# One common list of steps replaced by an order of its own for TensorE, ScalarE and VectorE

**Trace summary.** One profiled execution on the slowest core, in us unless ns is written; L12 is line 12 of the kernel. 1 busy time (PEld: TensorE's weight loads), 2 busy tenths in 40 slices (PEclk: granted clock), 3 DMA queues, 4 the chain that ended last, 5 costly groups with the idle time before them and its releaser, 6 DMA issues.

```text
span 233.9 us, 5568 instructions; the slowest of 8 cores (233.2 to 233.9 us)
## 1 busy us (share of the span) xinstructions
PE 184.0 (79%) x1944; PEld 124.5 (53%) x1944; DVE 143.5 (61%) x635; ACT 148.9 (64%) x530; POOL 20.6 (9%) x61
## 2 busy tenths in 40 slices
PE   7799768778887877798789787777799977767871
PEld 4465544455564655465556555445479655435541
DVE  0475785578875896858757765945630687357332
ACT  3079793098874895888677723647459669329740
POOL 8000111001020011000000122100200000000011
PEclk9999999999999999999999999999999999999998
DMA  6999999960000000000000000000000000000000
GB/s 112 307 297 282 339 303 342 353 224 4 0 4 0 3 1 0 3 0 4 0 4 0 3 1 0 4 0 4 0 0 3 0 0 3 1 0 3 1 3 21
DMA packets 3489, 15.38 MB, mean 66 GB/s; under 512 B 512, under 2 KB 2176, under 8 KB 2560
## 3 DMA queue, kind: packets, MB, share of 16 engines
q1 hardware_dynamic: 3456, 14.97, 20.7%
HBM read 14.90 MB, written 0.07 MB: 64 GB/s over the span
## 4 chain that ended last, share of the span: by engine, by line
PE 37%; ACT 29%; DVE 18%; issue 10%; POOL 4%; POOLq 0%; DVEq 0%; ACTq 0%
ACT probs L1151 21%; PE scores L872 7%; ACT probs_t L1163 6%; PE turned L891 6%; PE mixed L911 5%; PE chain_ps L933 4%; DVE probs L1250 3%; PE scores L933 3%; POOL rstd L813 3%; PE turned L823 3%; DVE X L1301 2%; DVE stats L1274 2%; PE scores L1052 2%; PE turned L1054 2%; PE scores L857 2%
## 5 line engine op out<-in xcount | busy, mean ns | idle before, releaser
L1151 ACT ACTIVATE probs<-probs,minus_max 128x256 f32<-128x256 f32 (+1 forms) x176 | 85.3, 487 | 28.2 <-DVE minus_max L1250 28.1
L891 PE MATMUL turned<-ident_in,probs 128*128 128x128 f32 x336 | 47.0, 278 | 6.7 <-ACT probs L1151 6.7
L891 PEld LDWEIGHTS turned<-ident_in,probs 128*128 128x128 f32 x336 | 36.4, 141 | 15.5 <-issue 12.8
L1163 ACT ACTIVATE probs_t<-turned 128x512 f32<-128x512 f32 (+1 forms) x63 | 33.2, 557 | 6.8 <-PE turned L891 6.8
L1151 ACT ACTIVATION_READ_ACCUMULATOR probs<-probs,minus_max 128x1 f32 x176 | 33.2, 188 | 0.0
L1250 DVE CUSTOM_DVE_ANT_0 probs<-scores,bias 128x256 f32<-128x256 f32 x64 | 23.2, 420 | 9.5 <-PE scores L872 9.5
L823 PE MATMUL turned<-filler 128*128 128x384 bf16 x115 | 26.7, 351 | 1.2 <-POOL filler L786 1.2
L1261 DVE COPY probs_t<-turned 128x512 f32<-128x512 f32 (+1 forms) x25 | 16.9, 677 | 9.5 <-PE turned L891 9.4
L809 POOL TENSOR_TENSOR variance<-moments,eps 128x1 f32<-128x1 f32 x21 | 4.1, 196 | 207.9 <-DVE moments L1276 207.9
L911 PE MATMUL mixed<-probs_t,x_values 128*32 128x128 f32 x288 | 14.4, 280 | 8.3 <-ACT probs_t L1163 7.4
L1250 DVE CUSTOM_DVE_ANT_0 probs<-scores,zeros 128x256 f32<-128x256 f32 x48 | 17.3, 420 | 3.4 <-PE scores L872 3.4
(11 more groups left out here) (221 smaller groups left out, 287.5 us busy)
## 6 DMA issues: line engine op xcount, KB each, us to landing
bias<-in_bias SPq DMA_DIRECT2D x4, 2048.0 KB, 28.1
w_l<-in_w_l SPq DMA_DIRECT2D x2, 1024.0 KB, 13.9
rows<-in_rows SPq DMA_DIRECT2D x1, 1728.0 KB, 15.2
rows<-in_rows SPq DMA_DIRECT2D x1, 448.0 KB, 7.3
w_l<-in_w_l SPq DMA_DIRECT2D x1, 384.0 KB, 14.4
w_l<-in_early SPq DMA_DIRECT2D x1, 320.0 KB, 5.2
w_l<-in_early SPq DMA_DIRECT2D x1, 192.0 KB, 3.5
w<-in_w SPq DMA_DIRECT2D x1, 192.0 KB, 16.4
```

The lines of the kernel that those rows point to most:

```text
L891: last = pe.transpose(turned[:, half, q * S + c * P:q * S + (c + 1) * P], probs[gi % 2][:, 2 * half + q, c * P:(c + 1) * P], ident[:, :])
L1151: last = act.activation(out, out, ACT.Exp, bias=minus_max_of(a, s, m, slice(pos, pos + 1)), scale=-1.0, accum_out=sums[s][:, head(a, m, po ...
L1163: act.activation(kept_part(probs_t[gi % 2][:, part * 512:(part + 1) * 512], a, s), kept_part(turned[:, part, :], a, s), ACT.Copy).then_inc ...
```

**Old kernel.**

| what | value |
|---|---|
| time, median of 3 runs | 235.87 us (235.45 to 235.98) |
| the profiled execution's own time | 235.72 us |
| its span on the slowest core (all cores: 233.2 to 233.9) | 233.9 us |
| TensorE busy, matmuls | 184.0 us (79%), x1944 |
| VectorE busy | 143.5 us (61%), x635 |
| ScalarE busy | 148.9 us (64%), x530 |
| GpSimd busy | 20.6 us (9%), x61 |
| granted TensorE clock, mean over the cores | 0.993 to 0.999 |

**Reference program.**

```
energy = jnp.einsum('bhsk,bhtk->bhst', Q, K)          # scores of one head: 256 x 256
score = jax.nn.softmax(energy / jnp.sqrt(...), axis=-1)
out = jnp.einsum('bhst,bhtk->bhsk', score, V)
...
x1 = _layernorm(x + z, ln1_g, ln1_b)                  # then projections, feed-forward, norms
...
def step(s, u_t):                                     # the recurrence of the third layer
    s = jax.nn.silu(s @ A.T) + u_t
    return (s, s)
```

**Patch.**

`Plan` still makes the common list. After that it is cut into pieces for each engine: for ScalarE and VectorE a group's core becomes four single heads, and a keep and a lane step are one piece each; for TensorE scores, turn, values and lane steps are pieces. `taken` then puts each engine's pieces into an order of its own: digit d takes the piece that stands d places behind the first that is left. GpSimd follows the steps of VectorE's order. The waits in the pieces are as before, but VectorE's three waits ahead of a group now stand ahead of its first head. The digits for the fillers are new (148 fillers in the two plans before, 102 after, by the sums of their digits), and their places are now counted along TensorE's order. No computation is changed.

```diff
+def taken(pieces, places):
+
+    left = list(pieces)
+    return [left.pop(COUNTS.index(place)) for place in places.ljust(len(left), "0")]
...
+        self.tensor_order = taken(self.tensor_pieces(), take_tensor)
+        self.scalar_order = taken(self.scalar_pieces(), take_scalar)
+        self.vector_order = taken(self.vector_pieces(), take_vector)
+        self.before, self.between = {}, {}
+        self.place_fillers()
...
+    def tensor_pieces(self):
+
+        for kind, n, m in self.order:
+            if kind in ("scores", "turn", "values") or kind == "step" and n.on_pe:
+                yield kind, n, m
+
+    def scalar_pieces(self):
+
+        for kind, n, m in self.order:
+            if kind == "core":
+                for pos in range(4):
+                    yield "exp", n, m, pos
+            elif kind == "turn":
+                yield "keep", n, m, 0
+                if not self.kept_by_dve[self.base[n] + m]:
+                    yield "keep", n, m, 1
+            elif kind == "step" and (n.on_act or n.norms):
+                yield "step", n, None, None
+
+    def vector_pieces(self):
+
+        for kind, n, m in self.order:
+            if kind == "core":
+                for pos in range(4):
+                    yield "max", n, m, pos
+            elif kind == "turn" and self.kept_by_dve[self.base[n] + m]:
+                yield "keep", n, m, 1
+            elif kind == "step" and not n.on_act:
+                yield "step", n, None, None
...
+TAKE_TENSOR1 = "00010000000002120001011200000001001100000000001000010001001101100000012010111310201101010100111201013111002001110000110000001000001011102101000000000000120001000110003110000101"
+TAKE_SCALAR1 = "0000000004300001110000000021044000040002210111010030220000000000000003020010001000000004400200000200032222200004030004400200030002000002000030000000000050020000200000000030000002000300000021003000111210000200040000000000000000011000007000000003000040000000001"
+TAKE_VECTOR1 = "01000000000000111110302004000104000000111000110200000000000000000600000040000200000000300100020000000000003000044000100020000000010110200100000000400000001001111050300100000110000101111000020111100110001000200101000010000108800004000004000100002002002"
+TAKE_TENSOR3 = "000000000000210010110000000000100011"
+TAKE_SCALAR3 = "0000000040000000210000100000000000030000001000001"
+TAKE_VECTOR3 = "00000111110000000000110000000000000000010111"
...
@@ vector_phase
-                for pos in range(4):
-                    dve.tensor_tensor_reduce(probs[par][:, pos, 0:a.seen(s)], src[:, pos, :], added_to(a, s, m, pos), -1.0, HIGHEST,
-                                             ALU.add, ALU.min, accum_out=minus_max_of(a, s, m, slice(pos, pos + 1)))\
-                        .then_inc(sig["max_ready"], 1)
+                if pos == 0:
+                    dve.wait_ge(sig["scores_ready"], gi + 1)
...
+                dve.tensor_tensor_reduce(probs[par][:, pos, 0:a.seen(s)], src[:, pos, :], added_to(a, s, m, pos), -1.0, HIGHEST,
+                                         ALU.add, ALU.min, accum_out=minus_max_of(a, s, m, slice(pos, pos + 1)))\
+                    .then_inc(sig["max_ready"], 1)
```

More of the change, by code:

```diff
@@ L321, in step, with __init__ @@
         return t
+def taken(pieces, places):
+    left = list(pieces)
+    return [left.pop(COUNTS.index(place)) for place in places.ljust(len(left), "0")]
 class Plan:
-    def __init__(self, jobs, first, behind, fills, pairs, early, kept, fillers):
+    def __init__(self, jobs, first, behind, fills, pairs, early, kept, fillers, take_tensor, take_scalar, take_vector):
         self.jobs = jobs
@@ L393, in __init__, with place_fillers @@
             self.pop(lane)
-        self.at_end = COUNTS.index(next(self.filler_counts, "0"))
+        self.tensor_order = taken(self.tensor_pieces(), take_tensor)
[3 more added lines that the diff above has]
+        self.place_fillers()
+        self.at_end = COUNTS.index(next(self.filler_counts, "0"))
+    def place_fillers(self):
+        turned, mixed, product = False, self.jobs[0][0].layer != "l3", None
+        self.seen = [0] * TILES
+        for at, (kind, n, m) in enumerate(self.tensor_order):
+            bank = None
+            if not turned:
+                bank = TURNED_BANK
+            elif mixed:
+                bank = MIXED_BANK
+            elif product is None or product.k <= self.seen[product.lane]:
+                bank = LANES_BANK
+            self.before[at] = bank, COUNTS.index(next(self.filler_counts, "0")) * (bank is not None)
+            if kind == "turn":
+                self.between[at] = TURNED_BANK2, COUNTS.index(next(self.filler_counts, "0"))
+                turned = True
+            elif kind == "values":
+                turned, mixed = False, m < self.jobs[n][0].groups - 1
+            elif kind == "step":
+                self.waited_for({n.lane: n.after} | n.others)
+                if n.bank == LANES_BANK:
+                    product = n
+            if kind in ("scores", "values") and m == 0:
+                self.waited_for(self.operands(n, 0 if kind == "scores" else 1))
@@ L456, in part @@
         self.clock.core(part, a, s, group, self.ready(a, s) if part == "scores" and m == 0 else 0.0)
-        self.fillers("none" if part == "core" else part, bank, m == a.groups - 1)
+        if part in ("turn", "values"):
+            self.turned = part == "turn"
+        if part == "values":
+            self.mixed = m < a.groups - 1
     def idle_bank(self):
@@ L468, in idle_bank @@
         return free[0] if free else None
[L470 to L481, removed]
     def waited_for(self, steps):
@@ L515, in pop @@
         queue[lane].pop(0)
-        idle, bank = self.idle_bank(), self.bank()
+        bank = self.bank()
         step = Step(name, lane, job, self.counts, bank, self.last_in.get(bank), self.cored)
@@ L529, in pop @@
         self.at[name, lane] = self.clock.step(step, others)
-        self.fillers("step" if step.on_pe else "none", idle)
         if queue is self.behind and step.norms:
@@ L557 @@
 KEPT3 = "DDDADADA"
+TAKE_TENSOR1 = "00010000000002120001011200000001001100000000001000010001001101100000012010111310201101010100111201013111002001110000110000001000001011102101000000000000120001000110003110000101"
[4 more added lines that the diff above has]
+TAKE_VECTOR3 = "00000111110000000000110000000000000000010111"
 FILLERS1 = (
-    "0060004051200000001000000004000000000000300000000000242000350000000000000000101000000000000051400000"
-    "0000000000000000000000001020000000000000000000000000000000001000000003001000010100715000040712000010"
-    "010000016101008")
+    "0060005041200000000000000000000000000000000000010000141000303000000000000000000000000000000000000000"
+    "0000000000000000000000000000000000000000000000000000000000000000000000000000010100313001360002000000"
+    "000000000150006")
 FILLERS3 = (
-    "001010300140000000000000000062403000002001000008201")
+    "001010300140000000000000000062403000200000000008201")
 PLAN1 = Plan([(L0S, 0), (L0S, 1), (L0C, 0), (L0C, 1), (L1C, 0), (L1C, 1), (L1S, 0), (L1S, 1), (L2A, 0), (L2A, 1)],
-             FIRST1, [background(s) for s in range(TILES)], FILLS1, PAIRS1, EARLY1, KEPT1, FILLERS1)
-PLAN3 = Plan([(L3S, 0), (L3C, 0)], FIRST3, BEHIND3, FILLS3, PAIRS3, EARLY3, KEPT3, FILLERS3)
+             FIRST1, [background(s) for s in range(TILES)], FILLS1, PAIRS1, EARLY1, KEPT1, FILLERS1,
+             TAKE_TENSOR1, TAKE_SCALAR1, TAKE_VECTOR1)
+PLAN3 = Plan([(L3S, 0), (L3C, 0)], FIRST3, BEHIND3, FILLS3, PAIRS3, EARLY3, KEPT3, FILLERS3,
+             TAKE_TENSOR3, TAKE_SCALAR3, TAKE_VECTOR3)
 def build(nc, t):
@@ L803, in _ @@
                 sig = signals[ph]
-                for kind, st, _ in plan.order:
+                for kind, st, _, _ in plan.vector_order:
                     if kind != "step" or not st.norms:
@@ L992, in lane_step @@
                 last.then_inc(sig[f"product_ready{st.lane}"], 1)
-            first_values = next(at for at, (kind, _, _) in enumerate(plan.order) if kind == "values")
-            for at, (kind, n, m) in enumerate(plan.order):
+            first_values = next(at for at, (kind, _, _) in enumerate(plan.tensor_order) if kind == "values")
+            for at, (kind, n, m) in enumerate(plan.tensor_order):
                 if ph == 3 and at == first_values:
                     pe.wait_ge(verdict, 1)
-                if ph != REDO and at in plan.before:
+                if ph != REDO:
                     keep_warm(pe, *plan.before[at])
@@ L1142, in scalar_phase, with core_exp @@
         def scalar_phase(act, ph, plan, sig, need):
-            def core_exp(n, m):
+            def core_exp(n, m, pos):
                 a, s = plan.jobs[n]
                 gi = plan.base[n] + m
-                seen = a.seen(s)
-                for pos in range(4):
[L1149 to L1154, removed]
+                act.wait_ge(sig["max_ready"], 4 * gi + pos + 1)
+                out = probs[gi % 2][:, pos, 0:a.seen(s)]
```

(36 more changed lines are left out.)

**Effect.** New time over old: 0.9158, so faster.

The changed kernel takes 215.70 us (median, 214.82 to 217.56) beside 235.68 us of the kernel before: ratio 0.9158, 95% interval 0.9134 to 0.9182, so 20 us or 8.4% less. Lines 1151, 891, 1163, 911, 1250, 1261 and 823 of before are 1211, 954, 1223, 974, 1308, 1319 and 886 of after. Eight more stand at the very start outside the digits, so the trace of before has 157 filler products of this line and that of after 110.

A forecast was written before the change was run, and what follows sets the result against it. The prediction took the kernel to be bound by hand-overs between engines in a fixed order, no engine being full. It summed 235.87 - 4.0 (pieces leaving earlier) - 0.8 (fewer fillers) = 231.1 us, range 227.0 to 236.0 in 8 of 10 cases.

The forecast's parts named there:

- The direction: Whole kernel: faster, 231.1 us predicted; faster by over 0.2% was given 0.83.
- the first term, 4.0 us: Steps and copies moved between heads: some 8 of 44 groups gain 0.5 us each on the chain, 4.0 us.
- An order cannot remove those: Waits where an attention ends and the next needs norms and projections: an order only shortens what stands in between.
- three rows of waits: ScalarE for maxima 28.1 us, VectorE for scores 18.2 us and for transposed halves 9.4 us; 55.7 us together.
- The fillers' term, 0.8 us: 46 fillers fewer, past the start: 1.6 us were in the way, of which 0.8 us is counted as gain.
- The rival: Late exps delay transposes (2.9 us), clock below 0.99 in norm stretches: 237.5 us; slower by over 0.2% had chance 0.11.

**Why the prediction was wrong.**

The change gave every engine its own order of single heads, copies and steps; the kernel went from 235.68 to 215.70 us, ratio 0.916.

**The main cause.** The busy time of ScalarE and VectorE stayed (148.9 and 148.8 us; 143.5 and 142.9 us) and their idle time fell by 19 us each: with orders of their own that fit each other, an engine stands less at the head of its queue before a piece that isn't ready. In the four attentions in the middle (the second layer's, on both tiles) ScalarE went from 77% to 89% busy and the stretch from 59.1 to 50.2 us. The part that could be isolated best is the place of the copies of the transposed halves, 39 of which now leave between two heads of a later group: with them alone put behind the last of these heads again the kernel took 229.97 us, 14.3 us more. On cores at a full clock (0.996 and 0.999) it is 11.8 us more, and 56.2 instead of 50.2 us in the four middle attentions. With the four heads of each group kept together on ScalarE and VectorE, copies and lane steps before or behind them, the kernel took 225.92 us. No engine's order carries the gain by itself. With VectorE's alone put back to that of the common list the kernel took 242.0 us and with TensorE's transposes put back behind the values 249.43 us; part of each is clock, but even the cores at 0.983 and 0.984 had spans of 231.8 and 241.3 us, beside 212 to 214.5 us with the change. TensorE's transposes ahead alone, in the kernel before, gave 238.61 us, and ScalarE's copies moved early by a fixed rule together with TensorE's transposes ahead 234.74 us. What it costs to put one part back is not its share of the gain: these costs (14.3, 26.3 and 33.7 us) add up to far more than 20 us, because a part that stays moved then waits for the one that was put back.

The Trainium skill, "Advanced Engine Details and Errata", section "Sequencer and Instruction Queues", has each engine's instructions pushed into its queue, where they wait for semaphores and resources. The traces agree: in the kernel before, a copy whose input was ready at 114.14 us left at 115.03, behind the exp ahead of it.

**The direction** (a step or copy between two heads leaves earlier, so the kernel gets faster) was right, and the direction alone: 231.1 us were predicted, with 227.0 as the lower end, and 215.70 were measured.

**The step that failed is the size of the first term, 4.0 us**, the gain of pieces that leave earlier: "I estimate that of the 44 groups some 8 have such a place, at 0.5 us". There were 39 copies and 35 lane steps between heads, and 23 groups whose transposes overtake the values. And the price was taken from one piece alone, an exp of 487 ns, when a copy that no longer stands 0.9 us behind the exps also releases the values and the next transposes: one group went from 3.18 to 2.59 us, which is 0.6 us in one group. In place of the 4.0 us the new orders brought 20 us, together with fewer fillers; the place of the copies accounts for 11.8 us at a like clock when it alone is undone.

**"An order cannot remove those" waits** was half right. The long waits at an attention's end stayed (the longest of ScalarE for a maximum 4.3 and 4.4 us), but its waits for maxima fell from 16 to 11 and from 28.1 to 21.9 us, and VectorE's for scores and transposed halves from 27.6 to 16.5 us. The prediction counted only three rows of waits, and left out the 13.3 us in 22 waits that TensorE stood for ScalarE's copies, which fell to 0.8 us. But that row was no price either: with ScalarE's copies early and TensorE's transposes ahead, and VectorE on the order of the kernel before, it fell to 0.4 us and the kernel took 234.74 us; on cores with a clock like that of the kernel before the gain was some 3 to 4 us. With TensorE's transposes ahead alone, 13.0 us of waits for the copies stood in place of 13.3: they had moved from the values to the next transposes.

**The fillers' term, 0.8 us of gain from 46 fewer products of zeros (they are 47), had the wrong sign in the old order.** With the new filler numbers alone, in the kernel before, it took 244.14 us, 8.2 us more, and the granted clock fell to 0.943 to 0.972: a stretch of 20.8 us at 1.00 took 23.4 us at 0.85, while three attentions whose clock stayed at 1.00 took 42.6 us as before. In the new order the clock is 0.990 to 1.000 with the same few fillers. There TensorE is busy with products other than these fillers for 70% of the span (175.7 less 25.4 us, of 214.5), before for 63% (184.0 less 36.7, of 233.9). That this is why they could go is argued and not shown, and what the fillers are worth in the new order wasn't measured. The Trainium skill, "TensorE: Matmul & The Clock Gate", section "HAM oscillation — how this bites in real kernels", tells of a kernel whose TensorE waits for a DMA between its groups of products and is throttled again each time. The trace of the kernel with fewer fillers agrees in this, though its TensorE waits for other engines: it was busy for 0.17, 0.33 and 0.49 us of the three microseconds from 72 to 75, and from 76 to 82 us the granted clock was 0.50.

**The rival** (exps pushed back by the pieces that overtake them, clock below 0.99, 237.5 us) did not come about in the change. By its own numbers it comes to 235.87 + 2.9 - 0.4 = 238.4 us. Both halves of it came about with orders that don't fit: with the copies early at a fixed place on both engines ScalarE stood 37.0 us for maxima instead of 28.1, the clock was 0.959 to 0.984, and the kernel took 247.46 us.

**Open.** TensorE's transposes ahead of the values can't be priced alone: putting them back behind the values blocks the other two queues, and the clock falls with it. ScalarE on the order of the kernel before beside the other two as changed wasn't tried, nor the new orders with the old fillers, nor the lane steps between heads alone. Why a piece's best place differs from group to group was not taken apart.

**What to carry to other kernels.**

With several engines that each work through their instructions in order, no common list fits all: write the order of each engine by itself and in pieces as small as one copy or one head, so that work that is ready never stands behind work that isn't. Look at the idle time of an engine such as ScalarE over whole stretches in which it isn't full (here 14 of 59 us, of which 9 went), and don't take the rows of single waits for a price: they move from engine to engine. Change the orders together and measure them together; one of them alone, or one rule for all groups, gave from 1 us less to 14 us more here. Read the granted clock with each order, since the number of fillers that keeps it up was not the same for the old and the new one.

**What the runs showed of the hardware that was not expected.**

Taking out 47 short products of zeros (326 ns each at the full clock; all fillers of their line together went from 36.7 to 27.8 us of TensorE's busy time) made the kernel 8.2 us slower, and the loss goes with the clock: with them the cores had 0.993 to 0.999, without them 0.943 to 0.972, and three attentions at 1.00 took 42.6 us with and without them.

The clock has two levels, and the means over a span hide them. In the kernel with fewer fillers TensorE was busy for 0.17, 0.33 and 0.49 us of the three microseconds from 72 to 75, and from 76 to 82 us the granted clock was 0.50, the lower level, before it was 1.00 again from 84 us on. In the kernel with the transposes ahead alone it was 0.50 from 72 to 83 us, and 1.00 from 84 us on.

The cores of one run pay by their clocks: with VectorE's order put back, the core at 0.970 took 234.1 us and the one at 0.921 took 240.8 us. So an experiment that idles TensorE more than the kernel it is compared with must be read by its clock first, or core by core.
